# Four graph layers on eight cores: the attention's residual and bias summed on TensorE, its norm read from PSUM, and a new order of work in attention and in the three GAT stages

## The chip, the cores and the metric

The kernel runs on the 8 cores of one Trainium2 chip, each core on one of the eight graphs of the batch, with no exchange between them. The metric is device time in microseconds (us) of the slowest core. Traces and rows are those of core 0, which was the slowest in the profiled execution.

## The reference

`x` is (8, 1024, 128), `adj` is (1024, 1024). Four layers run in turn, each on a normalized input and with its result added to `x`:

```
for layer in (attention, gat1, gat2, fc_and_hand):
    h = max(layernorm(x), 0)
    x = x + layer(h)

attention:  q, k, v = h Wq'+bq, h Wk'+bk, h Wv'+bv          (4 heads of 32)
            p = clip(q k' / sqrt(32), -10, 10), -10 where adj == 0
            z = softmax(p) v Wo' + bo + h
            result = (z - mean z) * rsqrt(var z + eps) * gamma + beta
gat1, gat2: H = h W;  e = leaky_relu(H a1 + (H a2)', 0.2), masked by adj
            result = softmax(e) H        (gat1: elu of it)
fc_and_hand: an MLP, a GAT without a mask on 256 columns, an MLP, a masked GAT
```

## The kernel before

All data of a core stays on chip. The 1024 nodes are 8 tiles of 128 rows (`NT = 8`), or 4 pairs of tiles. Everything is fp32. Each engine has an instruction list written out by hand; engines wait for one another by counting semaphores, and each engine executes its own list in order.

**Attention** runs in 16 units `u`. A unit is a 128-key chunk against 512 queries (units 0 to 7) or two chunks against 256 queries (8 to 15). For each unit TensorE makes the scores (line 943) in PSUM banks 0 to 3, ScalarE takes the exponential of them in two halves (line 1013), VectorE clips and masks the weights in two halves (line 1102), and TensorE makes the context (line 966) and the row sums (line 971). Scores of unit u+1 stand ahead of the context of unit u in TensorE's list. The softmax's denominators come by groups `g` of units (`GROUPS`: 4, 4, 4, 2, 2): ScalarE copies the sums, TensorE turns them (`sumsT`, line 878), VectorE takes reciprocals and splits them in two parts (lines 1124 to 1172), TensorE turns those (`rows`, line 885), ScalarE copies them (`recR`, line 1044), TensorE spreads them (`R`, line 881), VectorE multiplies each R with a context (line 1139) and adds it to a total (line 1158). The output product `O` with Wo (line 892, and line 910 for the last two tiles) is made in three pieces: tiles 0 to 3, 4 and 5, 6 and 7. `class Jobs` writes down, unit by unit, where these small jobs stand: `at[u]` is ahead of the context of unit u-1, `late[u]` behind it. Jobs take turns in PSUM banks 6 and 7, and a job waits until the job before it in its bank has been read.

The residual: early on VectorE makes `hb` = max(y, 0) + bo (`vector_hb`, line 1180) and later adds each piece of `O` to it (lines 1144 and 1260). The sum z lies in SBUF. From it VectorE makes the norm's statistics, `vector_centre` (line 1185) and `vector_x` (line 1193), and then the statistics of the next layer's norm. The first four tiles go through this while the last units still run; the rest is `vector_tail`.

**A GAT stage** (gat1, gat2, and hand at the end) has for each tile t on VectorE: the masked maximum (`vector_max`, line 270), two small operations on it (`vector_shift` line 278; line 290), the scores (`vector_scores`, line 286), the reciprocal of the row sum (line 295), and, three or four tiles later, `vector_finish` and steps of the next norm. ScalarE takes the exponential (line 351) and copies the turned weights out of PSUM (line 358); TensorE turns the weights with 8 transposes (line 399) and multiplies them with H (8 products, line 417, shown as 16 instructions). ScalarE then makes gat1's two output functions (`scalar_outs`, lines 367 and 368). The maximum of tile t+1 is made ahead of the scores of tile t:

```
self.vector_max(dve, 0)
for t in range(NT + 6):
    if t + 1 < NT:
        self.vector_max(dve, t + 1)
    if t < NT:
        self.vector_shift(dve, t)
        self.vector_scores(dve, t)
```

In the last turns of a stage the next layer's first products are made in between (`early`, `late`): hT, s2 and H of a pair as soon as its two normalized tiles `y` are there. The norm's `rstd` is made on GpSimd (line 133), so a tile goes VectorE, GpSimd, VectorE.

**Warming.** TensorE's clock has two levels, 1.2 and 2.4 GHz; a granted clock of 0.50 in a row is the lower one. `tensor_warm` (line 410) puts two times 8 transposes with no use for their result ahead of a GAT stage's first tile.

## Time and profile before

| | |
|---|---|
| median of 3 runs | 278.65 us (277.46 to 278.83) |
| profiled execution: its own time | 277.68 us |
| profiled execution: span of core 0 | 275.9 us (1.8 us less than its time) |
| attention from its first score to the next norm | about 13 to 103 us |
| gat1, gat2 from the first maximum | 105.65 and 146.36 us |
| fc; hand from the first maximum | about 177 us; 240.70 us |
| busy share of the span | TensorE 84%, VectorE 71%, ScalarE 56%, GpSimd 14% |

In the rows below, PE is TensorE's multiplier, DVE VectorE, ACT ScalarE, POOL GpSimd. A row of the timeline gives the start in us from the span's start, the time of the instruction (or of several in a row, "x8"), the engine, the line of the code, and the operands. Idle time of the engine ahead of it stands in brackets with the instruction that ended it.

### The profile page before, as it was taken

Reading aid. Unit: us, or ns where it says so; the run is one execution under the profiler, and the core shown is the slowest. Engines: PE = TensorE matmul, PEld = TensorE weight load, DVE = VectorE, ACT = ScalarE, POOL = GpSimd, SP = SyncE. Lnnn points to the kernel's source line nnn. Section 1 sums busy time; section 2 is a strip of 40 time slices with the busy share of each in tenths; the row PEclk is TensorE's granted clock in tenths of the full one; section 3 lists DMA queues with packets and bytes.
Section 4 is the critical chain, followed back from the end, with each engine's and each line's share of the span. In section 5 each row is a group of like instructions: output and inputs, shape, how many; then the busy total and the mean of one; then the engine's idle time right before and its main releaser. Section 6 shows DMA issues by size and latency. Waiting matters only on the chain.

```text
span 275.9 us, 4581 instructions; the slowest of 8 cores (273.5 to 275.9 us)
## 1 busy us (share of the span) xinstructions
PE 230.6 (84%) x1646; PEld 173.6 (63%) x1646; DVE 195.2 (71%) x502; ACT 155.4 (56%) x273; POOL 39.8 (14%) x68
## 2 busy tenths in 40 slices
PE   7889969899895856798958999989699988749993
PEld 7544223354533745697947899967488877539883
DVE  1799897989999686989447998300854324299963
ACT  2276657999853134686842777355211223539893
POOL 2500940000011130023220034200000000001111
PEclk9999997999999599799985899999689999999999
DMA  5998520540000000000000000000000000000001
GB/s 146 273 319 252 176 78 0 153 154 2 0 2 1 0 4 0 0 4 0 4 0 0 0 2 1 0 2 0 0 0 0 2 0 0 0 5 0 21 19 38
DMA packets 4758, 11.44 MB, mean 41 GB/s; under 512 B 384, under 2 KB 2432, under 8 KB 4608
## 3 DMA queue, kind: packets, MB, share of 16 engines
q1 hardware_dynamic: 4736, 11.16, 13.3%
q8 instruction: 13, 0.21, 0.3%
q14 instruction: 9, 0.07, 0.1%
HBM read 10.63 MB, written 0.52 MB: 40 GB/s over the span
## 4 chain that ended last, share of the span: by engine, by line
PE 43%; DVE 32%; issue 12%; ACT 9%; DMA 1%; POOL 1%; DVEq 0%; ACTq 0%; POOLq 0%; SPq 0%
PE psum L662 11%; DVE gat_y L270 7%; DVE gat_t L286 7%; PE psum L417 6%; DVE att_wt L1102 5%; PE psum L943 4%; PE psum L399 3%; PE psum L526 3%; ACT att_wt L1013 2%; PE psum L230 2%; PE psum L509 1%; PE psum L910 1%; DMA x<-in_x 1%; DVE att_total L1158 1%; DVE ln_stats L112 1%
## 5 line engine op out<-in xcount | busy, mean ns | idle before, releaser
L1102 DVE SCALAR_TENSOR_TENSOR att_wt<-att_wt,clip_high 128x1024 f32<-128x1024 f32 x32 | 40.0, 1292 | 1.5 <-ACT att_wt L1013 1.5
L1013 ACT ACTIVATE att_wt<-psum,bounds 128x1024 f32<-128x1024 f32 x32 | 34.0, 1115 | 8.0 <-PE psum L943 8.0
L399 PE MATMUL psum<-ident,gat_pr 128*128 128x128 f32 x192 | 27.5, 289 | 9.7 <-ACT gat_pr L351 9.7
L662 PE MATMUL psum<-fc_H,clip_high 128*128 128x257 f32 x128 | 31.7, 406 | 3.4 <-DVE clip_high L560 3.4
L417 PE MATMUL psum<-gat_H,gat_prT 128*128 128x128 f32 x256 | 32.1, 279 | 0.1
L662 PEld LDWEIGHTS psum<-fc_H,clip_high 128*128 128x128 f32 x128 | 25.9, 205 | 7.9 <-issue 3.7
L417 PEld LDWEIGHTS psum<-gat_H,gat_prT 128*128 128x128 f32 x256 | 30.5, 195 | 0.5 <-ACT gat_prT L358 0.2
L133 POOL TENSOR_TENSOR ln_rstd<-ln_var_eps,minus_half 128x1 f32<-128x1 f32 (+2 forms) x21 | 19.3, 918 | 79.2 <-DVE ln_var_eps L120 79.2
L399 PEld LDWEIGHTS psum<-ident,gat_pr 128*128 128x128 f32 x192 | 22.4, 147 | 12.9 <-ACT gat_pr L351 12.8
L351 ACT ACTIVATE gat_pr<-gat_t,gat_shift 128x1024 f32<-128x1024 f32 x16 | 18.4, 1149 | 15.0 <-DVE gat_shift L290 9.3
L358 ACT ACTIVATE gat_prT<-psum 128x1024 f32<-128x1024 f32 x24 | 24.3, 1014 | 0.0
L270 DVE CUSTOM_DVE_ANT_0 gat_y<-gat_s2row,nbias 128x1024 f32<-128x1024 f32 x16 | 19.3, 1216 | 5.0 <-ACT gat_s2row L251 5.0
L943 PE MATMUL psum<-att_qT,att_kT 32*128 32x256 f32 (+1 forms) x192 | 19.2, 500 | 1.5 <-ACT att_wt L1013 1.4
L286 DVE SCALAR_TENSOR_TENSOR gat_t<-gat_s2row,gat_H,gat_y 128x1024 f32<-128x1024 f32 x16 | 20.5, 1278 | 0.0
L623 ACT ACTIVATE fc_ev<-fc_v 128x256 f32<-128x256 f32 x8 | 3.3, 418 | 30.4 <-DVE fc_v L585 30.4
L966 PE MATMUL psum<-att_wt,att_vn 128*32 128x256 f32 (+1 forms) x192 | 17.1, 458 | 1.2 <-DVE att_wt L1102 0.6
L971 PE MATMUL psum<-att_wt,att_hot 128*32 128x512 f32 x128 | 16.7, 593 | 0.0
L417 PE MATMUL psum<-hand_H,gat_prT 128*128 128x128 f32 x128 | 15.9, 278 | 0.0
L943 PEld LDWEIGHTS psum<-att_qT,att_kT 32*128 32x128 f32 x192 | 8.5, 188 | 10.9 <-ACT att_wt L1013 8.7
L435 POOL TENSOR_TENSOR gat_part<-gat_rv,fc_o_less 128x128 f32<-128x128 f32 x8 | 4.2, 530 | 75.7 <-ACT gat_rv L368 75.7
L417 PEld LDWEIGHTS psum<-hand_H,gat_prT 128*128 128x128 f32 x128 | 14.8, 192 | 0.3
L351 ACT ACTIVATE gat_pr<-gat_t,hand_shift 128x1024 f32<-128x1024 f32 x8 | 9.2, 1150 | 6.3 <-DVE hand_shift L290 4.7
(156 smaller groups left out, 404.1 us busy)
## 6 DMA issues: line engine op xcount, KB each, us to landing
adj<-in_adjT SPq DMA_DIRECT2D x8, 512.0 KB, 7.3
adj<-in_adj SPq DMA_DIRECT2D x8, 512.0 KB, 3.9
later<-in_later SPq DMA_DIRECT2D x1, 1420.0 KB, 13.5
x<-in_x SPq DMA_DIRECT2D x2, 256.0 KB, 3.8
out_x<-x SPq DMA_DIRECT2D x4, 128.0 KB, 1.8
first<-in_first SPq DMA_DIRECT2D x1, 257.0 KB, 5.2
```

The costliest lines, as they stand in the source:

```text
L133: pool.tensor_tensor(self.rstd[:, t0:t1], self.var_eps[:, t0:t1], minus_half[:, t0:t1], ALU.pow).then_inc(self.rstd_made, t1 - t0)
L270: dve.tensor_tensor_reduce(self.m["y"][:, t % 2, :], self.s2row[:], self.nbias[:, t, :], 0.25, LOWEST, ALU.subtract, ALU.max, self.u[:, t: ...
L286: dve.scalar_tensor_tensor(out=self.m["t"][:, t % 2, :], in0=self.s2row[:], scalar=self.H[:, t, MINUS_S1:MINUS_S1 + 1], in1=self.m["y"][:, ...
L351: act.activation(m["pr"][:, t % 3, :], m["t"][:, t % 2, :], ACT.Exp, bias=self.shift[:, t:t + 1], scale=STEEP, accum_out=self.den[:, t:t + ...
L358: act.activation(self.m["prT"][:, t % 2, :], self.turned(t), ACT.Copy).then_inc(self.prT_made, 1)
L399: last = pe.transpose(self.turned(t)[:, j * P:(j + 1) * P], self.m["pr"][:, t % 3, j * P:(j + 1) * P], self.w["ident"])
L417: last = pe.matmul(self.acc(t), self.m["prT"][:, t % 2, j * P:(j + 1) * P], self.H[:, j, 0:F], start=(j == 0), stop=(j == NT - 1))
L662: last = pe.matmul(self.acc(t), self.prT[:, j, t * P:(t + 1) * P], self.H[:, j, 1:W2 + 2], start=(j == 0), stop=(j == NT - 1))
L943: last = pe.matmul(self.scores[:, h, s * width:(s + 1) * width], self.qkT["k"][own, c * P:(c + 1) * P], self.qkT["q"][own, start:start + w ...
L966: pe.matmul(ctx[h * D:(h + 1) * D, cols], self.vn[:, c, h * D:(h + 1) * D], self.wt[:, u % WT_RING, h, cols], start=True, stop=True, tile_ ...
L1013: act.activation(self.wt[:, u % WT_RING, 2 * p:2 * p + 2, :], self.scores[:, 2 * p:2 * p + 2, :], ACT.Exp, bias=self.w["minus_clip"][:], s ...
L1102: dve.scalar_tensor_tensor(out=wt, in0=wt, scalar=LOWEST_WEIGHT, in1=high, op0=ALU.max, op1=ALU.min).then_inc(self.wt_made, 1)
```

## The change

- Residual and bias: `vector_hb` and the three additions of `O` to it are gone. TensorE puts them into the same PSUM accumulation as `O`: for each tile one product of hT with the identity and one product of a row of ones with the bias (`tensor_residual`), ahead of the products with Wo. The norm's statistics and `vector_centre` read z from PSUM; the centred rows go to a buffer of their own. The PSUM bank of a piece is given back after `vector_centre`.
- Order in attention: group 0's `rows` and its first two `R` move from late[5] and at[6] to at[6] and late[6]. The piece `O` of tiles 0 to 3 moves from late[12] to late[13]. `vector_x` and the next norm's statistics of the first four tiles move from unit 15 into `vector_tail`, behind the last addition; the step that lets ScalarE normalize these tiles moves with them.
- GAT stages: the maximum of tile t is made right ahead of its own scores. From t = 8 on, `scalar_outs` stands ahead of the next layer's products in ScalarE's list. The next norm's steps of tiles 5 to 7 are done one tile after the other (`EAGER`), not spread over three turns.
- Warming: the second 8 transposes wait for the first scores and not for the second maximum; 8 more stand behind the first tile's transposes, and 8 in gat1's preparation behind the second pair's H.
- A constant row of ones is set on GpSimd at the start, and waits for constants count 7 and not 6.

```diff
@@ -157,6 +159,18 @@
             eng.wait_ge(self.y_made, tiles - self.by_act)
+
+
+class ZNorm(Norm):
+
+
+    def __init__(self, c, tag, att, ctx):
+        super().__init__(c, tag, None, None, None, ctx)
+        self.att = att
+
+    def vector_stats(self, dve, t):
+        self.att.wait_z(dve, t)
+        dve.bn_stats(self.stats[:, t, :], self.att.z(t)).then_inc(self.stats_made, 1)
@@ -324,11 +338,9 @@
-        self.vector_max(dve, 0)
         for t in range(NT + 6):
-            if t + 1 < NT:
-                self.vector_max(dve, t + 1)
             if t < NT:
+                self.vector_max(dve, t)
                 self.vector_shift(dve, t)
@@ -381,9 +393,12 @@
                 self.scalar_evacuate(act, t - 1)
-            early(t)
+            if t < NT:
+                early(t)
             if 0 <= t - 2 < NT:
                 self.scalar_outs(act, t - 2)
+            if t >= NT:
+                early(t)
             if 0 <= t - 3 < NT:
@@ -402,12 +417,17 @@
-
-        for made in (1, 2):
-            pe.wait_ge(self.H_made, PAIRS)
-            pe.wait_ge(self.y_max, made)
+        pe.wait_ge(self.H_made, PAIRS)
+        for made, count in ((self.y_max, 1), (self.t_made, 1)):
+            pe.wait_ge(made, count)
             for j in range(WARM):
                 pe.transpose(self.turned(0)[:, 0:P], self.w["ident"], self.w["ident"])
+
+    def tensor_fill(self, pe):
+
+        pe.wait_ge(self.y_max, 2)
+        for j in range(WARM):
+            pe.transpose(self.turned(1)[:, 0:P], self.w["ident"], self.w["ident"])
@@ -423,6 +443,8 @@
                 self.tensor_turned(pe, t)
+            if t == 0:
+                self.tensor_fill(pe)
             early(t)
@@ -720,11 +742,16 @@
             self.at[u] += [("sumsT", g, 0)]
+            if g == 0:
+                self.at[u + 1] += [("rows", g, 0)]
+                self.late[u + 1] += [("R", g, 0), ("R", g, 1)]
+                self.at[u + 2] += [("R", g, 2), ("R", g, 3)]
+                continue
             self.late[u] += [("rows", g, 0)]
...
                     self.at[u + 1 + i // 2] += [("R", g, i)]
-        self.late[12] += [("O", 0, 0)]
+        self.late[13] += [("O", 0, 0)]
         self.late[15] += [("sumsT", 3, 0), ("R", 2, 2)]
@@ -821,15 +848,32 @@
         self.added = c.sem(f"{tag}_added")
-        self.z_made = c.sem(f"{tag}_z_made")
         self.zg_made = c.sem(f"{tag}_zg_made")
-        self.hb_made = c.sem(f"{tag}_hb_made")
         self.xb_made = c.sem(f"{tag}_xb_made")
         self.work_used = [c.sem(f"{tag}_work_used{b}") for b in range(8)]
-        self.z_norm = Norm(c, f"{tag}_z", self.z, None, self.z_made, tmp)
+        self.z_norm = ZNorm(c, f"{tag}_z", self, tmp)
...
         return self.psum[:, self.jobs.bank(job), :]
+
+    def z(self, t):
+
+        if t < HALF_TILES:
+            return self.res(("O", 0, 0))[:, t * P:(t + 1) * P]
+        if t < NT - LAST:
+            return self.res(("O", 1, 0))[:, (t - HALF_TILES) * P:(t - HALF_TILES + 1) * P]
+        return self.scores[:, t - (NT - LAST), 0:F]
+
+    def wait_z(self, eng, t):
+        if t < NT - LAST:
+            eng.wait_ge(self.work_full, self.jobs.full(("O", t // HALF_TILES, 0)))
+        else:
+            eng.wait_ge(self.O_done, t - (NT - LAST) + 1)
+
+    def tensor_residual(self, pe, t):
+
+        pe.matmul(self.z(t), self.hT[:, t * P:(t + 1) * P], self.w["ident"], start=True, stop=False)
+        pe.matmul(self.z(t), self.ones[:], self.w["later"][0:1, LATER["bo"]], start=False, stop=False)
@@ -884,13 +928,15 @@
         else:
+            pe.wait_ge(self.consts_made, CONSTS)
             pe.wait_ge(self.added, ADDS[k])
...
             for t in range(width // P):
+                self.tensor_residual(pe, start // P + t)
                 for s in range(HALF // width):
...
                     last = pe.matmul(dst[:, t * P:(t + 1) * P], self.total[:, k, at:at + P], w["later"][:, LATER["wo"]],
-                                     start=(s == 0), stop=((s + 1) * width == HALF))
+                                     start=False, stop=((s + 1) * width == HALF))
         last.then_inc(self.work_full, 1)
@@ -1000,6 +1045,10 @@
             for j in self.jobs.late[u]:
+                if j == ("O", 1, 0):
+                    pe.wait_ge(self.exp_made, 2 * UNITS)
+                    for t in range(NT - LAST, NT):
+                        self.tensor_residual(pe, t)
                 self.tensor_job(pe, j)
@@ -1104,7 +1153,7 @@
         kind, k, h = job
-        if kind in ("turn", "q", "setup", "rows"):
+        if kind in ("turn", "q", "setup", "rows", "O"):
             return
@@ -1137,14 +1186,6 @@
             dve.tensor_tensor(dst, res, self.ctxu[:, g % 2, i, :], ALU.mult).then_inc(used, 1)
-        else:
-            start, width, _, _ = PIECES[k]
-            tiles = slice(start // P, (start + width) // P)
-            dve.wait_ge(self.hb_made, k + 1)
-            dve.tensor_tensor(self.z[:, tiles, :], rows[:, 0:width // P, :], self.hb[:, tiles, :],
-                              ALU.add).then_inc(self.z_made, width // P)
-            dve.wait_ge(self.z_made, (start + width) // P)
-            dve.sem_inc(used, 1)
@@ -1171,26 +1212,20 @@
-    def vector_hb(self, dve, k):
-
-        tiles = slice(HALF_TILES * k, HALF_TILES * (k + 1))
-        dve.wait_ge(self.norm.y_made, HALF_TILES * (k + 1))
-        dve.wait_ge(self.w["later_here"], 16)
-        bo = self.w["later"][:, LATER["bo"]].rearrange("p (o f) -> p o f", o=1).broadcast_to([P, HALF_TILES, F])
-        dve.scalar_tensor_tensor(out=self.hb[:, tiles, :], in0=self.y[:, tiles, :], scalar=0.0, in1=bo, op0=ALU.max,
-                                 op1=ALU.add).then_inc(self.hb_made, 1)
-
     def vector_centre(self, dve, t):
         dve.wait_ge(self.z_norm.mv_made, t + 1)
-        dve.scalar_tensor_tensor(out=self.z[:, t, :], in0=self.z[:, t, :], scalar=self.z_norm.mv[:, t, 0:1],
+        dve.scalar_tensor_tensor(out=self.zg[:, t, :], in0=self.z(t), scalar=self.z_norm.mv[:, t, 0:1],
                                  in1=self.w["later"][:, LATER["gamma"]], op0=ALU.subtract,
                                  op1=ALU.mult).then_inc(self.zg_made, 1)
+        if t in (HALF_TILES - 1, NT - LAST - 1):
+            dve.wait_ge(self.zg_made, t + 1)
+            dve.sem_inc(self.work_used[self.jobs.bank(("O", t // HALF_TILES, 0))], 1)
...
         dve.wait_ge(self.zg_made, t + 1)
-        dve.scalar_tensor_tensor(out=self.x[:, t, :], in0=self.z[:, t, :], scalar=self.z_norm.rstd[:, t:t + 1],
+        dve.scalar_tensor_tensor(out=self.x[:, t, :], in0=self.zg[:, t, :], scalar=self.z_norm.rstd[:, t:t + 1],
                                  in1=self.xb[:, t, :], op0=ALU.mult, op1=ALU.add).then_inc(self.x_out, 1)
@@ -1223,16 +1258,14 @@
                     self.vector_job(dve, j)
-            if u in (2, 3):
-                self.vector_hb(dve, u - 2)
+            if u < UNITS - 1:
+                for kind, g, i in self.jobs.late[u]:
+                    if kind == "R":
+                        self.vector_add(dve, g, i)
             if u == 13:
...
                     self.vector_centre(dve, t)
-            if u == 15:
-                for t in range(HALF_TILES):
-                    self.vector_x(dve, t)
-                next_norm.vector_statistics(dve, 0, HALF_TILES)
         self.vector_tail(dve, next_norm)
@@ -1244,21 +1277,19 @@
         job("R", 2, 3)
-        next_norm.vector_minus_mr(dve, 0, HALF_TILES)
         job("R", 3, 0)
...
         self.vector_add(dve, 3, 1)
-        job("O", 1, 0)
+        for t in range(HALF_TILES):
+            self.vector_x(dve, t)
+        next_norm.vector_statistics(dve, 0, HALF_TILES)
         z_norm.vector_statistics(dve, second[0], second[-1] + 1)
+        next_norm.vector_minus_mr(dve, 0, HALF_TILES)
         for t in second:
             self.vector_centre(dve, t)
-        for t in third:
-            dve.wait_ge(self.O_done, t - third[0] + 1)
-            dve.tensor_tensor(self.z[:, t, :], self.scores[:, t - third[0], 0:F], self.hb[:, t, :],
-                              ALU.add).then_inc(self.z_made, 1)
         z_norm.vector_statistics(dve, third[0], NT)
@@ -1442,13 +1474,19 @@
                         norm.vector_stats(dve, i - 1)
+                    if EAGER <= i - 1 < NT:
+                        norm.vector_mean(dve, i - 1)
+                        norm.vector_eps(dve, i - 1, i)
+                        if i - 1 == EAGER:
+                            norm.vector_scale(dve, i - 2)
+                        norm.vector_scale(dve, i - 1)
                 def after(i):
-                    if 0 <= i - 1 < NT:
+                    if 0 <= i - 1 < EAGER:
                         norm.vector_mean(dve, i - 1)
-                    if 0 <= i - 2 < NT:
+                    if 0 <= i - 2 < EAGER - 1:
                         norm.vector_scale(dve, i - 2)
-                    if 0 <= i - 1 < NT:
+                    if 0 <= i - 1 < EAGER:
                         norm.vector_eps(dve, i - 1, i)
@@ -1550,6 +1588,10 @@
                 gat1.tensor_H(pe, p)
+            pe.wait_ge(norm1.mv_made, NT - 2)
+            att.wait_used(pe, ("rows", 4, 0))
+            for _ in range(WARM):
+                pe.transpose(psum[:, 7, 0:P], w["ident"], w["ident"])
             for p in range(2, PAIRS):
```

The remaining lines of the diff set `CONSTS = 7` and `EAGER = 5`, replace `hb` by the buffer of the centred rows and `ones`, and let the last piece's products accumulate from the start.

## Rows read from the trace of the kernel before

**Rows 1.** Busy time by stretch: us, then each engine, granted clock, DMA share, GB/s.

```profile
59.00:70.00 11.00, 9.69 (x118) 4.45 (x111) 10.16 (x14) 11.00 (x14) 0.00 (x0) 1.00 0.14 49
152.00:168.00 16.00, 15.23 (x127) 14.46 (x125) 15.97 (x49) 11.54 (x16) 2.91 (x2) 0.95 0.01 2
114.00:116.00 2.00, 2.00 (x11) 2.00 (x11) 2.00 (x7) 1.61 (x4) 0.00 (x0) 0.50 0.00 0
```

**Rows 2.** Timeline, attention's units 4 to 8: start, us, engine, line, [idle before <-releaser].

```profile
33.23 0.99 DVE L1180 SCALAR_TENSOR_TENSOR att_hb<-y,later 128x512 f32<-128x512 f32 x1
...
36.56 2.12 ACT L1013 ACTIVATE att_wt<-psum,bounds 128x1024 f32<-128x1024 f32 x2 [0.29 <-PE psum L943]
...
40.90 0.95 PE L885 MATMUL psum<-ident,att_recT 128*128 128x128 f32 x4 [1.97 <-DVE att_recT L1172]
...
43.94 2.12 ACT L1013 ACTIVATE att_wt<-psum,bounds 128x1024 f32<-128x1024 f32 x2 [0.97 <-PE psum L943]
...
47.83 2.12 ACT L1013 ACTIVATE att_wt<-psum,bounds 128x1024 f32<-128x1024 f32 x2 [0.24 <-PE psum L943]
```

**Rows 3.** Timeline, attention's units 12 to 16, the same columns.

```profile
75.89 0.87 DVE L112 BATCH_NORM_STATS2 att_z_stats<-att_hb 128x6 f32<-128x128 f32 x4
...
76.70 1.07 PE L966 MATMUL psum<-att_wt,att_vn 128*32 128x256 f32 x16
...
84.05 1.13 DVE L1193 SCALAR_TENSOR_TENSOR x<-att_hb,att_z_rstd,att_xb 128x128 f32<-128x128 f32 x4
...
84.62 0.63 PE L878 MATMUL psum<-ident,att_sums_sb 128*128 128x128 f32 x4 [0.22 <-ACT att_sums_sb L1022]
...
87.06 0.35 DVE L1124 RECIPROCAL att_rec<-psum 128x32 f32<-128x32 f32 x1
```

**Rows 4.** Timeline, the end of attention.

```profile
91.65 2.05 PE L892 MATMUL psum<-later,att_total 128*128 128x128 f32 x8 [1.05 <-DVE att_total L1158]
92.02 0.68 DVE L1158 TENSOR_TENSOR att_total<-att_total,att_part 128x512 f32<-128x512 f32 x1
...
97.62 0.48 DVE L112 BATCH_NORM_STATS2 att_z_stats<-att_hb 128x6 f32<-128x128 f32 x2
```

**Rows 5.** Timeline, the first GAT stage from its start.

```profile
105.65 1.23 DVE L270 CUSTOM_DVE_ANT_0 gat_y<-gat_s2row,nbias 128x1024 f32<-128x1024 f32 x1 [2.12 <-ACT gat_s2row L251]
...
108.02 1.28 DVE L286 SCALAR_TENSOR_TENSOR gat_t<-gat_s2row,gat_H,gat_y 128x1024 f32<-128x1024 f32 x1
...
118.23 0.29 DVE L307 SCALAR_TENSOR_TENSOR gat_part<-gat_ev,gat_rv 128x128 f32<-128x128 f32 x1 [1.17 <-ACT gat_rv L368]
...
118.55 0.29 DVE L310 SCALAR_TENSOR_TENSOR x<-gat_part,x 128x128 f32<-128x128 f32 x1
118.76 1.22 DVE L270 CUSTOM_DVE_ANT_0 gat_y<-gat_s2row,nbias 128x1024 f32<-128x1024 f32 x1
...
120.90 1.95 PE L417 MATMUL psum<-gat_H,gat_prT 128*128 128x128 f32 x16
```

**Rows 6.** Timeline, the second GAT stage's first two groups of eight transposes.

```profile
151.47 1.97 PE L399 MATMUL psum<-ident,gat_pr 128*128 128x128 f32 x8
...
154.00 1.10 PE L399 MATMUL psum<-ident,gat_pr 128*128 128x128 f32 x8 [0.57 <-ACT gat_pr L351]
```

**Rows 7.** Timeline, two VectorE instructions of which the second needs the first.

```profile
101.48 0.30 DVE L116 BATCH_NORM_AGGREGATE ln_mean_var<-ln_stats 128x2 f32<-128x6 f32 x2
101.88 0.17 DVE L120 TENSOR_SCALAR ln_var_eps<-ln_mean_var 128x2 f32<-128x2 f32 x1
```

**Rows 8.** Timeline, the ends of the first and of the second GAT stage.

```profile
130.86 0.15 DVE L290 SCALAR_TENSOR_TENSOR gat_shift<-gat_masked_max,gat_below 128x1 f32<-128x1 f32 x1
...
132.02 1.16 ACT L351 ACTIVATE gat_pr<-gat_t,gat_shift 128x1024 f32<-128x1024 f32 x1
...
143.13 0.34 DVE L138 TENSOR_SCALAR y<-x,ln_mean_var,ln_rstd 128x128 f32<-128x128 f32 x1 [0.66 <-POOL ln_rstd L133]
...
170.15 1.14 ACT L351 ACTIVATE gat_pr<-gat_t,gat_shift 128x1024 f32<-128x1024 f32 x1
```

14 lines of the change are left out of this document (8 added, 6 removed).

## The prediction

> **What bounds the kernel now.** I read the chain of work that ended last first, to see which engine carries each stage, then busy time by stretch, then the timeline wherever the change touches the order. No engine bounds the whole. In attention's second half ScalarE is busy 11.00 us of 11.00 [rows 1], so time won ahead of it is kept. Just before that is a hole: unit 7's exponential starts at 43.94, though unit 6's ended at 36.56 + 2.12 = 38.68 [rows 2]. These starts are 7.4 apart, the next two (43.94, 47.83) 3.9. In gat2 VectorE is busy 15.97 of 16.00 [rows 1]: each extra tenth on VectorE counts there until the last scores are made. The fc stage between gat2 and hand is TensorE's and isn't touched. So the sum has four terms: attention up to gat1's first maximum, gat1, gat2, hand. I count times in the profiled execution.
>
> **Attention, group 0's jobs.** The hole comes from rows(0): it stands ahead of scores(7) in TensorE's list and waits 1.97 for VectorE's split until 40.90 [rows 2]. Moved behind scores(7), it no longer holds them. Scores(7) then start when the sixth exponential and context(4) are through, about 38.95 by my estimate. They took 2.09 at the lower clock (41.85, the end of rows(0), to 43.94), so some 1.1 at the upper one: exponential 7 at 40.2, 3.7 early. But the wait returns one unit later. R(0,0) and R(0,1) stand ahead of scores(8) and need recR, which ScalarE now does behind exponential 7 and a mask instruction. From the end of exponential 7 to the start of 8 was 47.83 - 46.06 = 1.77 [rows 2]; recR (half the columns of an exponential's 1.06, about 0.6), two products of 512 columns (about 0.75) and waits of 0.5 come in, all estimates, 1.85 together. Exponential 8 starts at 42.3 + 3.6 = 45.9 and not 47.83: 1.9 early, of which I keep **1.8** through the stretch where ScalarE is full. Ends: 1.0 and 3.7.
>
> The removed hb instructions (0.99 for the second [rows 2]) give nothing beside this: rows(0) would be ready at 40.9 with them and 40.0 without, and recR, behind the mask instruction, starts at 43.3 either way. If ScalarE were free they would be worth 0.9.
>
> **Attention, the piece O of tiles 0 to 3.** Sixteen records, which are 8 products, take 1.95 in a steady row, 0.24 each [rows 5]. It was 4 products, 1.0, and is 12, 2.8. A product with one row of weights is not in the trace: between nothing (8 products, 1.9) and the full price, and I take the full, since the columns that stream are as many. In old times: at its new place, behind context(12) and the second rows, it starts at about 74.5 (context(13) at 76.70 [rows 3] less the scores and R ahead of it, and 0.5 because O no longer stands ahead of scores(14)) and ends at 77.3. So z's statistics start 1.4 behind 75.89 [rows 3], with VectorE idle ahead of them. Statistics and centring of four tiles are 0.87 [rows 3], 0.5 for aggregates and epsilon, and 1.1 for four operations like vector_x's [rows 3]: 2.5. The trace has no statistics from PSUM; I add 0.2 to the 2.5 (ends nothing and 0.9, as much again as the statistics) and 0.1 for a wait: done at 80.1. Here is the second effect: R(2,1) shares this piece's bank and waits for the centring, and context(13) to (15) queue behind it on TensorE. From context(13) at 76.70 to the end of the last sums' transposes at 84.62 + 0.63 it was 8.55 [rows 3]; without its waits 8.1. From 80.5 that gives 88.6, so the last reciprocal comes at 88.7 and not at 87.06: 1.6 late. This swallows what moving vector_x and the statistics away should give: from 84.05 to 87.06 they held VectorE for 2.4 [rows 3], one addition being the rest.
>
> **Attention's end.** From the reciprocal to the last addition (87.06 to 92.02) nothing is added and 0.4 falls away (a small step and a wait): 1.2 late at 92.02 [rows 4]. Then come the 2.4 that were moved here, the statistics of tiles 4 and 5 (0.48 as in [rows 4], 0.30 and 0.17 as in [rows 7]), a wait for GpSimd's rstd (0.3, estimated) and their centring (0.6, two like the four in 1.13): the last two tiles' statistics at 97.5 to 98.1 against 97.62 [rows 4]; I take the later with 0.1 for PSUM, 0.6 late. On TensorE the piece of tiles 4 and 5 doubles from 4 to 8 products. At the lower clock, where it ran (2.05 for 4, 0.51 each [rows 4]), that is 4.1 and the last statistics would come at 99.2; at 0.24 each it is hidden behind VectorE. I take the second, since the residual products of tiles 6 and 7 now fill the wait ahead of it. The first tiles' normalization by ScalarE, now behind the moved steps, makes the first pair's products about 1.2 later; TensorE had to wait for tiles 4 and 5 behind them anyway, and the 8 warming transposes (1.10 for 8 [rows 6]) overrun by some tenths only the third pair's, not the last's, turn. Attention: -1.8 + 0.6 = **-1.2**, ends -3.0 (the extra products free) and +0.2 (lower clock, 1.0 kept above).
>
> **gat1.** Without the prefetched maximum the first scores start at 105.65 + 1.15 + 0.18 = 106.99 instead of 108.02 [rows 5]. The price: `vector_shift` now waits for the instruction just ahead of it. An addition that needs its forerunner starts 0.32 behind its start (118.23, 118.55), one that needs nothing 0.21 (118.55, 118.76 [rows 5]): 0.11. For an aggregate it's 0.10 behind the end (101.48 + 0.30 to 101.88 [rows 7]), which would make 0.18. I take 0.11, 0.9 for eight tiles.
>
> The page "VectorE: DVE Perf Modes" of the Trainium skill, under "The DRAIN you can't avoid", says that the next operation starts only when the pipeline is empty and that a semaphore costs nothing extra. By it the price is nothing; [rows 5] show 0.32 against 0.21 and disagree.
>
> Where the 1.03 goes: VectorE does the same eight maxima before the last scores, so it gains only what it idled. It idled 1.17 at 118.23 for ScalarE's first output [rows 5]. That chain starts 0.95 earlier with the second exponential, and a further 0.87 if the second tile's transposes run at the upper clock (1.97 against 1.10 [rows 6]) thanks to the 8 new ones; at 114 to 116 the clock was 0.50 [rows 1]. I take 1.3. From there the last scores have one more maximum and four waits ahead (1.6): 0.3 later than before. But the last exponential, at 132.02 with no idle ahead of it, stood 1.0 behind the end of its shift (130.86 + 0.15 [rows 8]), held by ScalarE's own earlier work, which now comes earlier; 0.9 of that is slack, so it comes 0.6 earlier. In the tail `scalar_outs` no longer waits behind hT and s2, and the last tile is scaled straight after its sum: it waited at 143.13 [rows 8] behind tile 6's three steps, 0.7, and tile 5's cost 0.2. gat1: -0.6 - 0.9 = **-1.5**, ends -2.7 (no price, upper clock) and -0.3.
>
> The page "TensorE: Matmul & The Clock Gate" of the Trainium skill, Part 4, says transposes don't count as busy for the clock. By it the fill does nothing, the 1.3 is 0.95 and gat1 gives -1.1. In gat2 the second eight transposes ran at the upper clock (1.10) after nothing but transposes in that stage [rows 6], which disagrees; in gat1 the clock fell to 0.50 [rows 1] after 24 of them, which agrees.
>
> **gat2 and hand.** VectorE has no idle time to win, so the last scores come 0.9 later. gat2's last exponential at 170.15 [rows 8] has no idle ahead of it either: I give it 0.7 of slack, an estimate a little below gat1's 0.9: **+0.2**, ends -0.4 (no price, ScalarE binds) and +0.9. The quicker last norm there hides: fc's next turn comes behind the last tile's products on TensorE. Hand is alike, with a small wait won beside that: **0**, ends -0.5 and +0.8.
>
> **Sum:** -1.2 - 1.5 + 0.2 = -2.5. On the profiled time 277.68 that is 275.2, on the median 278.65 it's 276.15; I say **275.7**, between them; the rivals are counted from the same middle, 278.2.
>
> **Rivals.** (1) VectorE's self-wait is dearer. It is paid 24 times where VectorE binds. At 0.30 instead of 0.11 it takes 24 x 0.19 = 4.6, 280.3, slower; it turns the sign from 0.22 on. Against it: no pair in [rows 5] or [rows 7] exceeds 0.18. (2) TensorE as attention's bound: O's 12 products and the held bank eat the 1.8 and 0.5 more, so attention costs 0.5 instead of giving 1.2: 277.4, no measurable change. For it: three contexts queue behind one centring. (3) Transposes don't hold the clock, in gat1 or ahead of the piece of tiles 4 and 5: 0.4 + 0.4 less, 276.5. (4) No price for the self-wait and a cheap one-row product: gat1 -2.4, gat2 -0.4, hand -0.5, attention -2.0, 272.9. (5) It does nothing: hidden everywhere, 278.2.
>
> **How the numbers follow.** A change under 0.5% (1.4 us) can't be told from none here. Chances: forecast 0.46, (4) 0.18, (3) 0.12, (2) 0.10, (5) 0.06, (1) 0.08. Faster: 0.46 + 0.18 + 0.12 = 0.76, same 0.16, slower 0.08. The range leaves out (1) and the outer part of (4): 273.0 to 278.5; the forecast's own is 274.3 to 276.9.
>
> **What would show it.** Right: exponential 8 some 1.9 earlier, context(13) behind the centring, a gap on VectorE ahead of z's first statistics; in the GATs 0.11 between maximum and next step; gat1 1.5 shorter. Wrong: that gap above 0.2, fc starting over a microsecond later after gat2's start, or attention ending no earlier than before.

## The result, and the profile after

| | before | changed |
|---|---|---|
| median | 278.65 us, 18 runs | 276.98 us (274.64 to 277.76), 19 runs |
| ratio, 95% interval | | 0.9939 (0.992 to 0.9958) |
| second series, with 5 runs | 278.42 us | 275.61 us, 0.990 (0.9878 to 0.9923) |
| profiled execution | 277.68 us, span 275.9 (core 0) | 274.64 us, span 272.8 (core 4) |

The change makes the kernel 0.6 to 1.0% faster; the forecast 275.7 lies between the two series. The profiled execution of the changed kernel is the quickest of its 19, so the difference of the two profiles, 3.0, is more than that of the medians, 1.7. Two series of one kernel lie 0.4% apart here, so every ratio below is to the kernel before in the same series, and a difference of less than 0.4% between two series is taken for nothing. In every comparison of this document executions in which one die ran at a lower clock are left out; of the kernel without the bias these were 3 of 7, of the three kernels with the cheap bias most (6 of 8, 4 of 7, 5 of 7), so that the medians of those three over all executions are 284.91, 285.61 and 285.06, and whether the kernels bring that about stays open.

The timeline of the changed kernel, attention's units 6 to 8 (start, us, engine, line; the idle time before and its releaser in brackets):

```profile
36.19 2.12 ACT L1062 ACTIVATE att_wt<-psum,bounds 128x1024 f32<-128x1024 f32 x2 [0.29 <-PE psum L988]
...
39.70 2.12 ACT L1062 ACTIVATE att_wt<-psum,bounds 128x1024 f32<-128x1024 f32 x2 [0.47 <-PE psum L988]
...
39.91 0.63 PE L929 MATMUL psum<-ident,att_recT 128*128 128x128 f32 x4 [0.28 <-DVE att_recT L1213]
...
42.75 0.59 ACT L1093 ACTIVATE att_recR<-psum 128x512 fp32r<-128x512 f32 x1
...
43.48 0.70 PE L925 MATMUL psum<-att_recR,att_select 128*128 128x512 f32 x2 [1.09 <-ACT att_recR L1093]
...
45.33 2.12 ACT L1062 ACTIVATE att_wt<-psum,bounds 128x1024 f32<-128x1024 f32 x2 [1.50 <-PE psum L988]
```

Against [rows 2], exponential 6 is 0.37 early before anything of the change acts. rows(0) waits 0.28 and not 1.97; exponential 7 comes 4.2 early, 8 only 2.5; ahead of it ScalarE idles 1.50 for scores(8), which stand behind the R at 43.48, which wait for recR.

The piece O of tiles 0 to 3 and what follows it:

```profile
71.11 0.39 PE L875 MATMUL psum<-ident,att_hT 128*128 128x128 f32 x2
...
71.43 0.48 PE L876 MATMUL psum<-later,att_ones 1*128 1x128 f32 x2
...
71.84 0.49 PE L938 MATMUL psum<-later,att_total 128*128 128x128 f32 x2
...
72.17 0.39 PE L875 MATMUL psum<-ident,att_hT 128*128 128x128 f32 x2
...
75.43 1.15 PE L988 MATMUL psum<-att_qT,att_kT 32*128 32x256 f32 x16
75.53 0.89 DVE L173 BATCH_NORM_STATS2 att_z_stats<-psum 128x6 f32<-128x128 f32 x4 [2.77 <-PE psum L938]
...
76.64 2.12 ACT L1062 ACTIVATE att_wt<-psum,bounds 128x1024 f32<-128x1024 f32 x2 [4.24 <-PE psum L988]
...
78.12 0.49 PE L925 MATMUL psum<-att_recR,att_select 128*128 128x512 f32 x1 [1.11 <-DVEq L1222]
...
78.54 1.07 PE L1011 MATMUL psum<-att_wt,att_vn 128*32 128x256 f32 x16
...
86.41 0.36 DVE L1173 RECIPROCAL att_rec<-psum 128x32 f32<-128x32 f32 x1 [1.38 <-PE psum L922]
```

Each tile is three products, 1.06 apart from tile to tile; the piece takes 4.32 (71.11 to 75.43, where scores(15) start). The last reciprocal is at 86.41, [rows 3] had 87.06. The end of attention and the start of gat1:

```profile
91.08 0.68 DVE L1199 TENSOR_TENSOR att_total<-att_total,att_part 128x512 f32<-128x512 f32 x1
...
91.69 0.71 PE L938 MATMUL psum<-later,att_total 128*128 128x128 f32 x4
...
96.23 0.49 DVE L173 BATCH_NORM_STATS2 att_z_stats<-psum 128x6 f32<-128x128 f32 x2
...
104.27 1.23 DVE L284 CUSTOM_DVE_ANT_0 gat_y<-gat_s2row,nbias 128x1024 f32<-128x1024 f32 x1 [2.12 <-ACT gat_s2row L265]
...
105.53 0.16 DVE L292 SCALAR_TENSOR_TENSOR gat_below<-gat_masked_max,gat_H 128x1 f32<-128x1 f32 x1
105.61 1.28 DVE L300 SCALAR_TENSOR_TENSOR gat_t<-gat_s2row,gat_H,gat_y 128x1024 f32<-128x1024 f32 x1
...
110.95 1.09 PE L414 MATMUL psum<-ident,gat_pr 128*128 128x128 f32 x8 [0.64 <-ACT gat_pr L363]
...
115.02 0.29 DVE L321 SCALAR_TENSOR_TENSOR gat_part<-gat_ev,gat_rv 128x128 f32<-128x128 f32 x1
```

Against [rows 4] the last addition and the third statistics are 0.94 and 1.39 early, O(1,0) is hidden. For gat1, the kernel before has on core 0, beside [rows 5], its second maximum and the second tile's transposes:

```profile
106.80 1.22 DVE L270 CUSTOM_DVE_ANT_0 gat_y<-gat_s2row,nbias 128x1024 f32<-128x1024 f32 x1
...
113.29 1.97 PE L399 MATMUL psum<-ident,gat_pr 128*128 128x128 f32 x8 [1.44 <-ACT gat_pr L351]
```

There the next step stands 1.15 behind the start of a maximum (105.65); here it waits for the maximum and stands 1.26 behind: the price 0.11. The second tile's transposes take 1.09 and not 1.97, and finish(0) has no idle time ahead of it. Busy time by stretch (us, PE, PEld, DVE, ACT, POOL, granted clock, DMA share, GB/s), for [rows 1]:

```profile
59.00:70.00 11.00, 10.22 (x134) 5.05 (x126) 10.79 (x13) 11.00 (x14) 0.00 (x0) 1.00 0.02 5
149.00:165.00 16.00, 14.73 (x126) 13.92 (x125) 15.79 (x46) 11.63 (x18) 3.74 (x3) 1.00 0.00 1
110.00:112.00 2.00, 1.36 (x12) 1.07 (x11) 1.97 (x4) 1.81 (x3) 0.00 (x0) 1.00 0.00 0
```

ScalarE is as full from 59 to 70 as before, VectorE nearly so in gat2, and at gat1's second tile the granted clock is 1.00 where it was 0.50.

By stage, in the profiled executions (attention ends with gat1's first maximum; all from the profiles' starts of the named instructions; fc runs from its own maximum of f2 to hand's first maximum, hand to the end of VectorE's last addition):

| kernel, core | unit 2's exponential to last reciprocal | to gat1 | gat1 | gat2 and fc's head | fc | hand |
|---|---|---|---|---|---|---|
| before, 0 | 65.22 | 18.59 | 40.71 | 45.67 | 48.67 | 32.96 |
| before, 2 | 63.65 | 18.59 | 40.71 | 45.67 | 48.67 | 32.96 |
| changed, first profile, 4 | 64.94 | 17.86 | 38.48 | 45.90 | 48.64 | 33.21 |
| changed, second profile, 2 | 64.81 | 19.46 | 37.76 | 45.90 | 48.70 | 33.23 |
| changed, second profile, 7 | 64.82 | 17.87 | 37.77 | 45.89 | 45.95 | 33.23 |

### The profile page after: what moved, and what is told of

Its sections match the earlier page's. It is cut to its first block, busy times and chain, and to the rows that moved or that the text cites. A ratio compares the mean times of both kernels' runs of the same rounds, so it can differ in the third digit from the quotient of the medians.

```text
span 272.8 us, 4697 instructions; the slowest of 8 cores (270.1 to 272.8 us)
## 1 busy us (share of the span) xinstructions
PE 234.7 (86%) x1710; PEld 177.2 (65%) x1710; DVE 196.1 (72%) x496; ACT 155.3 (57%) x273; POOL 39.3 (14%) x69
## 4 chain that ended last, share of the span: by engine, by line
PE 42%; DVE 27%; issue 16%; ACT 13%; POOL 2%; DVEq 0%; ACTq 0%; POOLq 0%
PE psum L684 11%; DVE gat_y L284 9%; ACT att_wt L1062 5%; DVE gat_t L300 4%; PE psum L988 4%; PE psum L437 3%; PE psum L548 3%; PE psum L1011 3%; PE psum L1016 2%; PE psum L1028 2%; PE psum L531 1%; PE psum L244 1%; DVE ln_stats L114 1%; POOL ln_rstd L135 1%; PE psum L414 1%
## 5 line engine op out<-in xcount | busy, mean ns | idle before, releaser
L414 PE MATMUL psum<-ident,gat_pr 128*128 128x128 f32 x192 | 25.8, 277 | 7.8 <-ACT gat_pr L363 7.8
L135 POOL TENSOR_TENSOR ln_rstd<-ln_var_eps,minus_half 128x1 f32<-128x1 f32 (+2 forms) x21 | 18.6, 887 | 84.3 <-DVE ln_var_eps L122 84.1
L437 PEld LDWEIGHTS psum<-gat_H,gat_prT 128*128 128x128 f32 x256 | 29.9, 192 | 0.7 <-ACT gat_prT L370 0.2
L414 PEld LDWEIGHTS psum<-ident,gat_pr 128*128 128x128 f32 x192 | 20.9, 141 | 11.1 <-ACT gat_pr L363 10.9
L363 ACT ACTIVATE gat_pr<-gat_t,gat_shift 128x1024 f32<-128x1024 f32 x16 | 18.4, 1148 | 14.9 <-DVE gat_shift L304 8.1
L988 PE MATMUL psum<-att_qT,att_kT 32*128 32x256 f32 (+1 forms) x192 | 18.3, 480 | 1.7 <-ACT att_wt L1062 1.6
L457 POOL TENSOR_TENSOR gat_part<-gat_rv,fc_o_less 128x128 f32<-128x128 f32 x8 | 4.8, 605 | 75.3 <-ACT gat_rv L380 75.3
L140 DVE TENSOR_SCALAR y<-x,ln_mean_var,ln_rstd 128x128 f32<-128x128 f32 x28 | 9.3, 378 | 6.1 <-POOL ln_rstd L135 6.0
```

The lines of the kernel that those rows point to most:

```text
L135: pool.tensor_tensor(self.rstd[:, t0:t1], self.var_eps[:, t0:t1], minus_half[:, t0:t1], ALU.pow).then_inc(self.rstd_made, t1 - t0)
L414: last = pe.transpose(self.turned(t)[:, j * P:(j + 1) * P], self.m["pr"][:, t % 3, j * P:(j + 1) * P], self.w["ident"])
L437: last = pe.matmul(self.acc(t), self.m["prT"][:, t % 2, j * P:(j + 1) * P], self.H[:, j, 0:F], start=(j == 0), stop=(j == NT - 1))
L988: last = pe.matmul(self.scores[:, h, s * width:(s + 1) * width], self.qkT["k"][own, c * P:(c + 1) * P], self.qkT["q"][own, start:start + w ...
```

## The experiments

**The changed kernel again**, for a second profile.

> The changed kernel itself once more, for a second profiled execution: the first was the quickest of its nineteen (274.64 against a median of 276.98). Theory A (each core's span is a fixed chain plus the stretches in which its granted clock stood at 0.50, and the time is that of the unluckiest of eight cores): cores with low stretches near 92 to 97, 140 to 151 and 191 to 199 end 2.5 to 3 us later than the cores without; attention's end on the former is 1.6 longer, fc 2.8 longer, the stages' other lengths (gat2 45.90, hand 33.22) the same to a tenth; 276 to 277.5. Rival (the later executions differ by their loads or by another engine): stages differ in length at an equal clock.

Measured: 275.61 us, a little below what Theory A expected. Two cores of that one execution, 5.2 us apart in span; core 2, then core 7, by stretch:

```profile
93.00:97.00 4.00, 4.00 (x21) 3.88 (x21) 2.89 (x18) 1.01 (x3) 1.67 (x2) 0.58 0.00 0
144.00:148.00 4.00, 2.62 (x14) 2.64 (x14) 3.92 (x9) 1.59 (x3) 0.00 (x0) 0.60 0.00 0
192.00:199.00 7.00, 5.33 (x13) 4.25 (x14) 6.79 (x16) 0.61 (x1) 0.00 (x0) 0.54 0.01 2
...
93.00:97.00 4.00, 3.32 (x29) 2.92 (x27) 3.16 (x20) 1.84 (x5) 1.75 (x3) 1.00 0.00 0
144.00:148.00 4.00, 3.10 (x25) 2.59 (x24) 3.96 (x9) 2.25 (x3) 0.00 (x0) 1.00 0.00 0
192.00:199.00 7.00, 7.00 (x33) 5.59 (x32) 6.51 (x16) 0.42 (x1) 0.00 (x0) 1.00 0.01 2
```

The two do the same work in stages of the same length, except where the clock stood at its lower level: near 93 to 97 (the way to gat1 1.59 longer on core 2) and 192 to 199 (fc 2.75 longer). With the first exponentials 0.84 apart that is the whole 5.2; the low stretch near 144 to 148 costs nothing, since gat2 is VectorE's. Where that stretch began before gat2, near 139.6 on cores 0, 1 and 3 of this execution and at 140.0 on core 4 of the first profile, gat1 is 0.7 to 0.8 longer (38.48 to 38.53 and not 37.77). A fourth place is early in attention: on cores 0 and 5 of the first profile the clock was low from 26 to 30, and their last reciprocal comes 1.65 later (66.47 and 66.45 and not 64.82). Ahead of fc's weighing TensorE idles 3.35 for VectorE on both cores. Over all 19 runs of the first series the cores' spans go from 268.8 to 276.0, while the time is that of the slowest of eight. But for the time, Theory A holds. So a single profiled core isn't the kernel: which stretches are low differs from core to core and from run to run.

**Group 0's order alone.**

```diff
+            if g == 0:
+                self.at[u + 1] += [("rows", g, 0)]
+                self.late[u + 1] += [("R", g, 0), ("R", g, 1)]
+                self.at[u + 2] += [("R", g, 2), ("R", g, 3)]
+                continue
...
```

> The kernel before with group 0's job order alone (rows(0) behind the next scores, the four R one and two units later); residual, GATs and drains as before. By the prediction's sum exponential 8 starts 1.8 to 2.1 us earlier against exponential 6 and ScalarE, which is full from there on, carries it to gat1's first maximum: 276.8 us against 278.65. Rival (TensorE bounds attention): exponential 8 comes as early, but a later wait on TensorE or VectorE gives it back before the last addition: 278.2 to 278.7, and attention's end within 0.4 of before.

Measured: ratio 1.0001 (0.9987 to 1.0014), no change in time. The kernel before on its core 2, whose clock stayed up at 41 to 45:

```profile
36.05 2.12 ACT L1013 ACTIVATE att_wt<-psum,bounds 128x1024 f32<-128x1024 f32 x2 [0.29 <-PE psum L943]
...
40.39 0.63 PE L885 MATMUL psum<-ident,att_recT 128*128 128x128 f32 x4 [1.97 <-DVE att_recT L1172]
...
42.16 2.12 ACT L1013 ACTIVATE att_wt<-psum,bounds 128x1024 f32<-128x1024 f32 x2
...
45.75 2.12 ACT L1013 ACTIVATE att_wt<-psum,bounds 128x1024 f32<-128x1024 f32 x2
...
49.34 2.12 ACT L1013 ACTIVATE att_wt<-psum,bounds 128x1024 f32<-128x1024 f32 x2
```

and the new order alone, core 1:

```profile
35.78 2.12 ACT L1018 ACTIVATE att_wt<-psum,bounds 128x1024 f32<-128x1024 f32 x2 [0.29 <-PE psum L948]
...
39.30 2.13 ACT L1018 ACTIVATE att_wt<-psum,bounds 128x1024 f32<-128x1024 f32 x2 [0.47 <-PE psum L948]
...
42.35 0.59 ACT L1049 ACTIVATE att_recR<-psum 128x512 fp32r<-128x512 f32 x1
...
43.08 0.70 PE L886 MATMUL psum<-att_recR,att_select 128*128 128x512 f32 x2 [0.50 <-ACT att_recR L1049]
...
44.93 2.12 ACT L1018 ACTIVATE att_wt<-psum,bounds 128x1024 f32<-128x1024 f32 x2 [1.50 <-PE psum L948]
...
49.25 2.12 ACT L1018 ACTIVATE att_wt<-psum,bounds 128x1024 f32<-128x1024 f32 x2 [0.48 <-PE psum L948]
```

On core 2 of the kernel before, exponential 8 is 3.59 behind exponential 7, and ScalarE is full from there on. On core 0, from which I predicted, it was as close (3.89), but exponential 7 was 1.27 later against exponential 6, because scores(7) ran at the lower clock [rows 2]. The new order wins 2.6 at exponential 7 and leaves 5.63 from there to 8 and 4.32 to 9. From exponential 6 to 9 it is 13.47 here and 13.29 on that core 2. The last reciprocal is 63.84 behind unit 2's exponential, against 63.65 there and 65.22 on the old core 0: it is the low stretch that goes, on the three cores that had it (0, 1 and 3). The end of attention takes this back on other cores. From the last reciprocal to gat1's first maximum it was 18.6 to 18.9 on seven cores and 19.9 on one; now it is 18.4 to 18.6 on three and 20.0 to 20.8 on five, on which the lower clock lasts longer or comes once more near 103. Core 3 of the kernel before, then of this one (columns as above):

```profile
86.00:96.00 10.00, 6.60 (x30) 5.65 (x31) 7.67 (x22) 2.13 (x5) 2.05 (x2) 0.66 0.00 0
...
86.00:96.00 10.00, 8.41 (x34) 7.27 (x35) 6.32 (x17) 2.14 (x5) 0.89 (x2) 0.50 0.00 0
```

The time is that of the rival. What does it is ScalarE's wait for R and recR and the clock at attention's end, and not TensorE's amount of work. What the order is worth inside the changed kernel, where that end runs mostly at the upper clock, no run shows.

One more thing stands in these rows. With the new order exponential 9 is 4.32 behind exponential 8 (and 4.33 in the next experiment, core 0), but 3.59 in the changed kernel (second profile, core 7). Up to there, but for a constant set at the start, these kernels differ in the hb instructions alone, so those cost about 0.7 at that place.

**The residual back on VectorE.**

```diff
-            for t in range(width // P):
-                self.tensor_residual(pe, start // P + t)
...
+            dve.tensor_tensor(self.z[:, tiles, :], rows[:, 0:width // P, :], self.hb[:, tiles, :], ALU.add)
```

> The changed kernel with the residual and bias added by VectorE again (the two hb instructions, O(0,0) in its old place, the additions to z, attention's end in the old order); group 0's order, the GATs without prefetched maximum, the fills and the drains by tile are those of the changed kernel. By the prediction's sum the residual's move costs attention 0.6, so this kernel is 0.6 us quicker than the changed one: 276.4. Rival: the products that were put on TensorE hold its clock at attention's end, where it stood at 0.50 for 7 us before and at 1.00 after, and VectorE is freed of the additions: this kernel is 1 us slower than the changed one, 278.0, and the low clock between 88 and 96 is back.

Measured: 275.02 us, 0.9888 (0.9867 to 0.9909). Against the changed kernel's two series that is a gain of 0.1 to 0.5%, so that the size of the difference stays open; the time is below what either side expected. The profile has the price of the move: the last reciprocal stands 63.84 behind unit 2's exponential on seven of its cores, against 64.8 in the changed kernel, 1.0 earlier, where 0.6 was expected. The low clock between 85 and 97 is back on all eight and takes more or less all of it back (18.45 to 20.0 from there to gat1, against 17.87 or 19.46): the rival's mechanism is there too, and about as large. The edit undoes all parts of the move at once; the next two take it apart.

**Without the bias's one-row products.**

```diff
-        pe.matmul(self.z(t), self.ones[:], self.w["later"][0:1, LATER["bo"]], start=False, stop=False)
```

> The changed kernel without the eight one-row products: attention's output bias is left out. Theory A (the piece O of tiles 0 to 3 sits on attention's path on TensorE, 4.3 us long, and its one-row products cost the full price): the piece shrinks by 1.7, scores(15), z's statistics and context(13) come 1.7 earlier, the last reciprocal 1.4 to 1.7 earlier, and 275.5 instead of the changed kernel's 276.98. Rival (VectorE's list at attention's end takes it up, or the clock falls there without these products): 276.7 to 277.2.

Measured: 272.01 us, 0.9784 (0.9754 to 0.9813). This kernel leaves the output bias out, so it shows a price and is no version to use. The same stretch as above, core 3:

```profile
73.10 0.39 PE L875 MATMUL psum<-ident,att_hT 128*128 128x128 f32 x2
...
73.32 0.39 PE L937 MATMUL psum<-later,att_total 128*128 128x128 f32 x2
...
73.54 0.39 PE L875 MATMUL psum<-ident,att_hT 128*128 128x128 f32 x2
...
74.98 1.15 PE L987 MATMUL psum<-att_qT,att_kT 32*128 32x256 f32 x16
75.08 0.89 DVE L173 BATCH_NORM_STATS2 att_z_stats<-psum 128x6 f32<-128x128 f32 x4 [0.33 <-PE psum L937]
```

Now a tile's two products are 0.22 each, 0.44 a tile, and the piece takes 1.9. So a one-row product costs 0.62 (1.06 - 0.44), nearly three times a full one: 0.41 to the next start and 0.1 more at each change of shape around it. The piece is 2.4 shorter, and so is the way to the last reciprocal (62.39 on core 6 and not 64.82): Theory A, and more than its 1.4 to 1.7. The time fell by more still, 3.6 against the second series: in this profile fc is 47.55 at most, where the changed kernel has up to 48.8, and why the low stretch there is shorter stays open. The page "TensorE: Matmul & The Clock Gate" of the Trainium skill, under "Why this matters for your kernels", says that a single product with K = 32 (weight rows) takes the same time as one with K = 128. For one row between products of 128 rows, these rows show otherwise: 0.62 against 0.22.

**O of tiles 0 to 3 behind context(13).**

```diff
-        self.late[13] += [("O", 0, 0)]
+        self.late[14] += [("O", 0, 0)]
...
-            if u == 13:
+            if u == 14:
                 self.z_norm.vector_statistics(dve, 0, HALF_TILES)
```

> The changed kernel with the piece O of tiles 0 to 3, z's statistics and centring one unit later, behind scores(15), R(2,0), R(2,1) and context(13). Theory A (it is the place that costs: scores(15), context(13) and R(2,1) queue behind the piece and its held bank): exponential 15 starts 4 us earlier, no R waits for the centring, the last reciprocal comes 1.1 or more earlier, 275.9. Rival (TensorE's amount of work between units 13 and 16 is what costs, wherever the piece stands): the last reciprocal comes within 0.4 of the changed kernel's, 276.6 to 277.2.

Measured: 0.9923 (0.9892 to 0.9954). Exponential 15 starts 4.35 earlier (50.82 and not 55.17 behind unit 2's), R(2,1) no longer waits for the centring, and the last reciprocal comes 0.7 earlier (64.14, core 0). In time that can't be told from the changed kernel. This lies between the two theories (1.1 or more, within 0.4): the place costs 0.7, the one-row products, by the experiment before, 2.4, so TensorE's amount of work is the larger part and the order the smaller.

**The old drains and ScalarE's old early steps.**

```diff
-                    if EAGER <= i - 1 < NT:
-                        norm.vector_mean(dve, i - 1)
-                        ...
-            if t < NT:
-                early(t)
+            early(t)
```

> The changed kernel with the next norm's steps behind each GAT tile in the old order (mean, scale of the tile before, epsilon one step behind each other) and ScalarE's early steps for the next GAT ahead of the outputs in every round. By the prediction's sum the tail of gat1 is 0.9 longer, gat2's hidden: 277.9. Rival (the tail's gain hides behind TensorE's or ScalarE's preparation of the next GAT): gat1 within 0.3 of the changed kernel's, 277.0 to 277.3.

Measured: 0.9999 (0.9979 to 1.002), 0.6 to 1.0% slower than the changed kernel. gat1 is 38.78 on cores whose clock stayed up, 1.0 longer than 37.77, and 39.3 to 40.15 on the others, whose clock fell near 139 to 152. So the drains and ScalarE's order are together worth 1.0, close to the 0.9 of the prediction, and a low clock in gat1's tail adds 0.5 to 1.4 here.

**Fills and prefetch.** The first of three kernels (prefetch) puts the prefetched maximum back, the second (no_fill) leaves out the new transposes (eight in each GAT and eight ahead of gat1's third pair), the third (prefetch_no_fill) does both. With the prefetch the second group of the old warming waits for the second maximum again.

```diff
 prefetch, prefetch_no_fill
+        self.vector_max(dve, 0)
         for t in range(NT + 6):
-            if t < NT:
-                self.vector_max(dve, t)
+            if t + 1 < NT:
+                self.vector_max(dve, t + 1)
...
 no_fill, prefetch_no_fill
-            if t == 0:
-                self.tensor_fill(pe)
...
```

> The changed kernel with the next tile's maximum made one tile ahead again in all three GATs; fills kept. Theory A (a self-wait costs 0.11 a tile, and the earlier first scores are worth what VectorE idled): the step from a maximum to the next operation is 1.15 again, gat2 and hand become 0.25 shorter each, gat1 starts its scores 1.03 later and becomes 0.5 to 1.0 longer: in all 277.0 to 277.5, about the changed kernel's 276.98 or a little above. Rival (no price for the self-wait): gat2 and hand stay as long as in the changed kernel, gat1 is 1.3 longer: 278.3.

> The changed kernel without its two new groups of eight warming transposes (the one ahead of gat1's third pair and the one behind the first tile's transposes). Theory A (the transposes hold the clock): the granted clock falls to 0.50 near 111 to 115 again, gat1's second tile's transposes take 1.97 and not 1.09, VectorE idles ahead of finish(0) again, gat1 is 0.9 longer: 277.9. Rival (they don't count, the clock stays up for another reason): the clock and gat1's length stay as in the changed kernel, 277.0.

> The changed kernel with the prefetched maximum back and without the two new groups of eight transposes: of gat1's edits only the drains by tile and ScalarE's order are left. Theory A (either of the two edits alone keeps the clock up at gat1's start, which is why leaving one out moved nothing): the granted clock falls to 0.50 near 112 to 116, the second tile's transposes take 1.97, VectorE idles ahead of finish(0), gat1 is 39.5 to 40 long, 278.0. Rival (the clock there is held by neither, but by what attention's end leaves): the clock stays at 1.00, gat1 37.9 to 38.4, 276.3 to 277.

Measured: prefetch 0.9919 (0.9888 to 0.995), no_fill 0.9957 (0.9938 to 0.9975), prefetch_no_fill 0.9998 (0.9973 to 1.0024). The second tile's transposes in prefetch, core 0, and then prefetch_no_fill, core 0, TensorE and VectorE:

```profile
111.47 1.09 PE L416 MATMUL psum<-ident,gat_pr 128*128 128x128 f32 x8 [0.57 <-ACT gat_pr L365]
...
113.48 1.97 PE L416 MATMUL psum<-ident,gat_pr 128*128 128x128 f32 x8 [1.44 <-ACT gat_pr L365]
...
118.64 0.29 DVE L321 SCALAR_TENSOR_TENSOR gat_part<-gat_ev,gat_rv 128x128 f32<-128x128 f32 x1 [1.39 <-ACT gat_rv L382]
```

In prefetch_no_fill both edits are undone, and six of eight cores have a low clock near 111 to 118. The old picture of [rows 5] and [rows 6] is back: 1.97 for the second tile's transposes, an idle 1.39 ahead of finish(0), gat1 39.3. With one of the two edits in place no core has it: gat1 is 37.89 with the fills alone (the same transposes 1.09) and 37.76 with the dropped prefetch alone, on the cores whose clock stayed up in its tail as well. So Theory A's longer gat1 (0.5 to 1.0, and 0.9) did not come in either of the first two kernels, and the 278.0 of the third did: at gat1's start the edits do the same thing, each is enough, and what each is worth can't be added up. The fills alone leave the shorter rest: gat2 45.67 and hand 32.96, against 45.90 and 33.22 without prefetch. In hand the dropped prefetch alone isn't enough on every core: without fills hand is 34.65 on two of eight, with a low clock near 242 to 246.

The two kernels with prefetch differ by transposes alone, and with them the clock stays up; the rule of the page "TensorE: Matmul & The Clock Gate" of the Trainium skill, Part 4, that transposes don't count for the clock, disagrees with that.

**A cheaper bias, more fills, O later**, each on top of the other: ScalarE adds the bias to hT once; the prefetch is back, and transposes fill TensorE's holes ahead of gat2 and of fc's weighing; the piece O stands behind context(13).

```diff
+            if u == BIAS_AT:
+                act.activation(self.hT[:], self.hT[:], ACT.Identity, bias=self.setup[:, 2 * GATS + 4:2 * GATS + 5])
...
+            for made, count in ((fc.f1_made, PAIRS - 1), (fc.f1_made, PAIRS), (fc.F_made, 1)):
+                pe.wait_ge(made, count)
+                for _ in range(WARM):
+                    pe.transpose(psum[:, 0, 0:P], w["ident"], w["ident"])
```

> The changed kernel with attention's output bias added to hT once by ScalarE at unit 3 (1,024 columns, about 1.1 us where ScalarE isn't full) instead of eight one-row products; the whole reference is computed. Theory A (the one-row products are what the residual's move costs): as the kernel without the bias, ratio 0.978 to 0.981, some 272.5 us; the last reciprocal 62.4 behind the first exponential of the row and not 64.9. Rival (the gain there came from elsewhere, or the 1.1 us on ScalarE pushes the exponentials back by as much): 274.5 or above.

> The same with the prefetched maximum back and more warming transposes: sixteen between gat1's last products and gat2's first, twenty-four ahead of fc's weighing. Theory A (the self-waits cost 0.25 in gat2 and in hand, and the lower clock at 140 to 150 and 190 to 199 costs fc 1.6 to 2.8 us on the core that sets the time): gat2 to fc's maximum 45.67, fc 45.95 on all cores, hand 32.96, 270.0 to 271.0. Rival (the clock falls a stage later instead, or the transposes delay the products): no quicker than the kernel with the cheap bias alone.

> The same again with the piece O of tiles 0 to 3 behind context(13). Theory A (at 8 products the piece still holds scores(15), context(13) and R(2,1)): another 0.5 to 1.0 off. Rival (TensorE's amount of work, not the order, sets the last reciprocal by now): within 0.3 of the kernel without this edit.

Measured: 0.9853 (0.9811 to 0.9895; 273.80 and 274.25 us), 0.9766 (0.9731 to 0.98; 271.18 to 272.13), 0.9707 (0.9666 to 0.9747; 269.85 and 270.04). Theory A expected 272.5 of the first, which lies between it and its rival, and 270.0 to 271.0 of the second; the third gained 1.5, where 0.5 to 1.0 was expected. The last one's core 7, which is its slowest:

```profile
27.00:31.00 4.00, 4.00 (x24) 0.96 (x20) 2.31 (x4) 0.91 (x3) 3.59 (x13) 0.57 0.85 238
92.00:101.00 9.00, 6.05 (x45) 5.03 (x43) 7.58 (x42) 3.92 (x11) 3.89 (x6) 1.00 0.01 2
137.00:150.00 13.00, 9.66 (x71) 8.16 (x72) 10.09 (x25) 5.48 (x11) 0.54 (x1) 1.00 0.00 0
189.00:199.00 10.00, 9.47 (x47) 7.59 (x47) 9.24 (x23) 1.02 (x2) 0.00 (x0) 1.00 0.01 2
```

On this core the clock stays at 1.00 in the last three, but it is the slowest for a low stretch early in attention, near 27 to 31: its last reciprocal stands 63.73 behind unit 2's exponential, on the other seven 62.1. Five of the others still have a low stretch near 95 to 101. fc is 45.94 to 45.97 on all eight cores of the two kernels with fills, and the spans of the last one's cores go from 265.9 to 268.1 only. It is the best version found, 2.9% under the kernel before, by two executions alone.

## Why the prediction was right, and which steps were not

The sum, -2.5, was near the profiles' -3.1 (0.37 of which is there before the change acts), and the time lies inside the range. The first series' 276.98 is just above the forecast's own 274.3 to 276.9, the second's 275.61 inside. The number is partly luck: both large terms of attention were too good, gat1's was too small, and the profiled core 0 happened to have the low stretch that the new order ends.

**Group 0's order, -1.8: wrong.** The step that failed is the baseline. 47.83 in [rows 2] holds a stretch of low clock that only three of eight cores had there, and I booked its end ("some 1.1 at the upper one") as a gain of the order. Against core 0 exponential 8 did come 2.1 earlier, as forecast; against core 2 of the kernel before it is 0.6, and alone the order gives nothing in time. The hb instructions, taken to give nothing beside it, were worth about 0.7 at exponential 9.

**The piece O, 2.8: mis-sized.** It took 4.3, because the one-row product, which I priced at 0.24, costs 0.62. Its queue went as said: VectorE idles 2.77 ahead of z's first statistics, R(2,1) waits 1.11 for the centring, context(13) stands behind. The last reciprocal, expected 0.2 early (-1.8 and 1.6 late), is 0.65 early against core 0, 1.3 late against the old core 2. Statistics from PSUM cost 0.02 for four, not 0.2.

**Attention's end.** From the last reciprocal to the last addition 0.4 less was expected, 0.29 came. The products of tiles 4 to 7 hid behind VectorE, as taken: the clock stayed up there in the first profile. Attention, -1.2 expected: -1.0 between the two profiled cores, and +0.45 from the old core 2 to the new core 7. On cores without the low stretch, then, attention ends no earlier than before, which the prediction itself had named as a sign of being wrong.

**gat1, -1.5: too small.** -2.2 in the first profile, -2.9 on core 7. The self-wait's 0.11 holds to the hundredth, the idle 1.17 went, the tail's 0.9 was 1.0. For the earlier second exponential and the upper clock I took 1.3, of which 0.6 was to be left at the last exponential; undoing both edits at gat1's start costs 1.3 to 1.6 on four cores and 2.1 to 2.3 on two, whose low stretch there lasts twice as long. The rest fits the low stretch in the old tail (from 143.5, with gat2 beginning at 146.36), which the sum hadn't; no run takes it by itself.

**gat2 +0.2, hand 0:** 0.23 and 0.25.

**The rivals.** (1), a dearer self-wait, falls: 0.11. (2), TensorE as attention's bound, is right on attention: it priced it at 0.5 and the cores without the low stretch show 0.45, through O's one-row products above all; but gat1 gained more than it allowed. (3) falls in part: transposes do hold the clock in gat1, but there the dropped prefetch does so too, and the fills' own 0.4 isn't seen; its other half, ahead of tiles 4 and 5, was not tested by itself. (4) and (5) fall: the one-row product was the dearest thing in the change. What I had no term for is the scatter: the slowest of eight cores, each with low stretches of its own.

## What to carry to other kernels

Look at the granted clock of several cores before you take a hole on one for the order's fault. Price an operation of a new shape by running it: eight small products, booked at 0.24 each, were the change's largest loss. If an edit ends a hole on TensorE, ask whether a few transposes end it for less, and count what is worth keeping from there.

## What the hardware showed that I had not expected

- A product (fp32) with one row of weights and 128 columns costs 0.62 us in a row of products with 128 rows, which cost 0.22.
- A low stretch of TensorE's clock cost the changed kernel 1.65 early in attention, 1.6 at attention's end, 0.7 to 0.8 in gat1's tail, up to 2.75 in fc and nothing in gat2, and the eight cores of one execution get different ones: spans of 268.9 to 274.1.
- bn_stats from PSUM took 0.89 for four, from SBUF 0.87.
